# Last norms moved into the next stage, and a drain written out engine by engine

**Profiler page.** One profiled execution on the slowest core, in us unless ns is written; L12 is line 12 of the kernel. 1 busy time (PEld: TensorE's weight loads), 2 busy tenths in 40 slices (PEclk: granted clock), 3 DMA queues, 4 the chain that ended last, 5 costly groups with the idle time before them and its releaser, 6 DMA issues. The chain is left out here.

```text
span 2029.7 us, 60826 instructions
## 1 busy us (share of the span) xinstructions
PE 1886.9 (93%) x23634; PEld 1257.2 (62%) x23634; DVE 1589.9 (78%) x3047; ACT 1610.3 (79%) x4069; POOL 1373.0 (68%) x2364
## 2 busy tenths in 40 slices
PE   5899999679999999999999999999999999999984
PEld 4456556446666666666666666666666666666662
DVE  5566777668888888888888888878888888888852
ACT  3676666358889888888889888888889888898874
POOL 0564554368877777787777777777777777777740
PEclk9899999889999999999999999999999999999998
DMA  4200000010000000001000010000100000000000
GB/s 124 83 1 1 2 1 1 1 44 2 7 18 24 28 7 8 18 6 46 7 7 18 2 50 7 8 7 13 50 8 7 5 15 7 7 7 2 8 7 26
DMA packets 53046, 35.15 MB, mean 17 GB/s; under 512 B 35716, under 2 KB 48392, under 8 KB 51992
## 3 DMA queue, kind: packets, MB, share of 16 engines
q1 hardware_dynamic: 50152, 29.00, 5.0%
q10 hardware_dynamic: 2608, 2.26, 0.4%
HBM read 23.88 MB, written 1.09 MB: 12 GB/s over the span
## 5 line engine op out<-in xcount | busy, mean ns | idle before, releaser
L1411 DVE TENSOR_TENSOR b_rot<-bank,tab 128x1024 f32<-128x1024 f32 x384 | 457.6, 1210 | 137.2 <-ACT b_sq L1289 136.3
L1556 POOL TENSOR_TENSOR b_qk<-b_rot 128x512 f32<-128x512 f32 x384 | 482.4, 1279 | 69.1 <-DVE b_rot L1411 69.0
L1317 ACT ACTIVATE b_pr<-bank,b_nb,b_rn 128x64 f32<-128x64 f32 x1536 | 461.3, 419 | 0.5 <-POOL b_nb L1593 0.5
L1081 PE MATMUL bank<-W,b_xT 128*128 128x512 f32 x768 | 411.1, 617 | 24.3 <-DVE b_rot L1411 16.0
L1159 PE MATMUL bank<-b_vo,b_zT 128*128 128x128 f32 x3072 | 358.9, 275 | 2.3 <-ACT b_gel L1325 2.3
L1159 PEld LDWEIGHTS bank<-b_vo,b_zT 128*128 128x128 f32 x3072 | 350.6, 192 | 3.9 <-issue 3.9
L1289 ACT ACTIVATE b_sq<-bank 128x512 f32<-128x512 f32 x384 | 225.8, 588 | 120.9 <-PE bank L1081 118.1
L1095 PEld LDWEIGHTS bank<-ident,b_qk 128*128 128x128 f32 x1536 | 184.5, 141 | 170.4 <-issue 152.9
L643 POOL TENSOR_TENSOR pr<-pr,rinv 128x128 f32<-128x128 f32 (+3 forms) x256 | 175.0, 722 | 141.6 <-DVE rinv L866 141.6
L1095 PE MATMUL bank<-ident,b_qk 128*128 128x128 f32 x1536 | 236.5, 277 | 7.1 <-POOL b_qk L1585 4.2
L1569 POOL TENSOR_TENSOR b_nt<-b_rn 128x32 f32<-128x32 f32 (+2 forms) x294 | 70.7, 241 | 238.5 <-DVE b_rn L1441 223.1
(11 more groups left out here) (175 smaller groups left out, 3018.6 us busy)
## 6 DMA issues: line engine op xcount, KB each, us to landing
W<-in_L_ffn_Wqkv SPq DMA_DIRECT2D x6, 1536.0 KB, 7.0
bias<-bias_rows SPq DMA_DIRECT2D x4, 1024.0 KB, 9.6
W<-in_L_ffn_Wo SPq DMA_DIRECT2D x6, 512.0 KB, 7.1
b_xs<-y SPq DMA_DIRECT2D x24, 128.0 KB
b_xs<-y SPq DMA_DIRECT2D x24, 127.0 KB
out<-x SPq DMA_DIRECT2D x4, 256.0 KB, 2.4
WF<-in_L_ffn_W SPq DMA_DIRECT2D x3, 341.0 KB
b_WF_odd<-in_L_ffn_W SPq DMA_DIRECT2D x3, 341.0 KB
```

What stands on the lines that cost most here:

```text
L1081: pe.matmul(PJ[j % 2][:, :], xT[:, WIN + t * P:WIN + (t + 1) * P], cols(W, i, WSZ, O_QKV + 512 * j, 512), start=True, stop=True).then_inc( ...
L1317: last = act.activation(pr[:, t % 2, q, e, :], SC[e][:, 2 * WIN * q:2 * WIN * (q + 1)], ACT.Exp, bias=nb[:, e, q:q + 1], scale=rn[:, t, h: ...
L1411: dve.tensor_tensor(rot2[:, j, :, :].rearrange("p k (h d) -> p k h d", d=DH), PJ[j % 2][:, :].rearrange("p (h d) -> p h d", d=DH).unsqueez ...
L1556: pool.tensor_tensor(halves(qk[:, t % 2, j, :]), halves(rot2[:, j, 0, :]), halves(rot2[:, j, 1, :])[:, :, ::-1, :], ALU.add).then_inc(adde ...
```

**Starting point.**

- time, median of 3 runs: 2028.32 us (2027.79 to 2029.08)
- span of the profiled execution: 2029.7 us
- TensorE (PE) busy: 1886.9 us, 93%
- VectorE (DVE) busy: 1589.9 us, 78%
- ScalarE (ACT) busy: 1610.3 us, 79%
- GpSimd (POOL) busy: 1373.0 us, 68%
- mean granted TensorE clock: 0.984

**Reference program.**

```python
x = x + attention_fwd(layernorm(x), ...)      # ends in layernorm(out @ Wo, g, b)
x = x + ffn_stack(layernorm(x), ...)

def ffn_stack(x, ...):
    for i in range(6):
        x = attn_layer(shift_tokens(x), Wqkv[i], q_scale[i], k_scale[i], Wo[i]) + x
        x = ffn_layer(shift_tokens(x), ln_g[i], ln_b[i], W1[i], b1[i], W2[i], b2[i]) + x
    return x

def shift_tokens(t):                          # second half of the features: from the token before
    a, s = split(t, 2, -1)
    return concat([a, pad(s, one row before)[:, :-1]], -1)

def attn_layer(x, Wqkv, qs, ksc, Wo):         # 16 heads of 64, windows of 32, look one window back
    q, k, v = split(x @ Wqkv, 3, -1)
    q, k = rotary(l2norm(q) * qs, l2norm(k) * ksc)
    return softmax(q @ k.T * 8 + window_mask) @ v @ Wo

def ffn_layer(x, g, bln, W1, b1, W2, b2):
    a, gate = split(layernorm(x) * g + bln @ W1 + b1, 2, -1)   # 341 wide each
    return a * gelu(gate) @ W2 + b2
```

**Modification.** Stage A ends after the last tile's copy; what is left of batch 3's norms (`r` from 4 to 11) runs in the first eight slots of stage B on VectorE. The slots stop after batch 23, and each engine has a drain of its own. The FFN of the last but one batch uses the score banks, the chunks of the last batch three pairs of banks. The shifted rows are fetched tile by tile, with 11 transfers a batch for 3. The FFN of the last layer adds into `x`, to which GpSimd has added `y` before, and SyncE stores from within the stage.

```diff
-    LAST = PAIRS * (NB - 1) + WO_AT + 12
+    LAST = PAIRS * (NB - 1) + WO_AT + NT
...
                 for b in range(NB):
-                    out_norm(b, g - WO_AT - PAIRS * b)
+                    r = g - WO_AT - PAIRS * b
+                    if b < NB - 1 or r < NORM_LATE:
+                        out_norm(b, r)
...
+    def ffn_banks(i, k):
+
+        pair = (OB, PJ, TR)[k] if i == LAST else SC if i == LAST - 1 else OB
+        return pair[1], pair[0]
...
-        for i in range(BATCHES + 3):
+        for i in range(BATCHES):
             for t in range(NT):
                 slot(i, t)
...
+                if (i, t) == (NB - 1, 0):
+                    pe.wait_ge(late_norm, LATE_NORM_STEPS)
                 pe.transpose(OB[1][:, 0:P], y_cols(i, t * P, P), ident[:, :]).then_inc(xt_mm, 1)
...
+            def drain():
+
+                end = TILES * DEPTH + NT
+                mask_scores(LAST, 2, True)
+                scores(LAST, 2, (0, 1, 2, 3, 4, 5, 6, 7))
+                for j in range(4):
+                    turn_qk(LAST, 3, j, True)
+                    if j == 1:
+                        expand(LAST - 2, 2, TILES * DEPTH, True)
+                attend(LAST, 0, (LAST - 2, 2), None, True)
+                mix(LAST, 1, True)
+
+                mask_scores(LAST, 3, True)
+                scores(LAST, 3, (0, 1, 2, 3, 4, 5, 6, 7))
+                contract(LAST - 2, end, True)
+                attend(LAST, 1, None, None, True)
+                mix(LAST, 2, True)
+
+                pe.wait_ge(yd, LAST - 1)
+                turn_xn(LAST - 1, end)
+                attend(LAST, 2, None, None, True)
+                mix(LAST, 3, True)
+                expand(LAST - 1, 0, TILES * DEPTH, True)
+                attend(LAST, 3, None, None, True)
+                expand(LAST - 1, 1, end, True)
+                expand(LAST - 1, 2, end, True)
+                contract(LAST - 1, end, True)
+
+                pe.wait_ge(yd, LAST)
+                turn_xn(LAST, end)
+                for k in range(3):
+                    expand(LAST, k, end, True)
+                contract(LAST, end, True)
...
             def add_ffn(i):
                 dve.wait_ge(y2_mm, i + 1)
                 rows = y_cols(i, 0, NTOK)
+                if i >= BATCHES - NB:
+                    dve.wait_ge(summed, i - (BATCHES - NB) + 1)
+                    rows = x_cols(i)
                 dve.tensor_tensor(rows, OB[1][:, :], rows, ALU.add).then_inc(yd, 1)
...
+                late = NORM_LATE + NT * i + t
+                if late < NORM_PIECES:
+                    out_norm(NB - 1, late)
                 if live(i):
                     rotate(i, t, 0)
...
+                row_sums(LAST, 3)
+                copy_z(LAST, 2)
+                turn_p(LAST, 3)
+                add_attention(LAST, 2)
+                copy_z(LAST, 3)
+                gate(LAST - 1, 0)
+                add_attention(LAST, 3)
+                gate(LAST - 1, 1)
+                seeds(BATCHES + 1, 0)
+                gate(LAST - 1, 2)
+                add_ffn(LAST - 1)
+                for k in range(3):
+                    gate(LAST, k)
+                add_ffn(LAST)
...
+            def sum_x(i):
+
+                pool.wait_ge(resid, NT * i + NT)
+                pool.tensor_tensor(x_cols(i), x_cols(i), y_cols(i, 0, NTOK), ALU.add).then_inc(summed, 1)
...
             def shift_y(i):
 
-                wait(sp, resid, NT * i + NT)
                 wait(sp, xnd, i)
-                rows = lambda s: y_cols(i, 0, NTOK, s).rearrange("p (t n) -> p t n", n=P)
-                sp.dma_start(xs[:, :, 0:DH], rows(slice(0, P))[:, :, 0:DH]).then_inc(xs_ld, 16)
-                sp.dma_start(xs[1:P, :, DH:P], rows(slice(0, P - 1))[:, :, DH:P]).then_inc(xs_ld, 16)
-                sp.dma_start(xs[0:1, 1:NT, DH:P], rows(slice(P - 1, P))[:, 0:NT - 1, DH:P]).then_inc(xs_ld, 16)
+                for t in range(NT):
+                    wait(sp, resid, NT * i + t + 1)
+                    rows = y_cols(i, t * P, P)
+                    sp.dma_start(xs[:, t, 0:DH], rows[:, 0:DH]).then_inc(xs_ld, 16)
+                    sp.dma_start(xs[1:P, t, DH:P], rows[0:P - 1, DH:P]).then_inc(xs_ld, 16)
+                    if t + 1 < NT:
+                        sp.dma_start(xs[0:1, t + 1, DH:P], rows[P - 1:P, DH:P]).then_inc(xs_ld, 16)
+
+            def store(i):
+
+                sp.wait_ge(yd, i + 1)
+                b = i % NB
+                sp.dma_start(out[b].rearrange("(t p) d -> p t d", p=P), x[:, NT * b:NT * (b + 1), :]).then_inc(stored, 16)
...
-        @block.vector
-        def _(dve):
-            for b in range(NB):
-                rows = x[:, NT * b:NT * (b + 1), :]
-                dve.tensor_tensor(rows, rows, y[:, NTOK * b:NTOK * (b + 1)].rearrange("p (t n) -> p t n", n=P),
-                                  ALU.add).then_inc(sum_ok, 1)
```

More of the change, by code:

```diff
@@ L1 @@
 from contextlib import ExitStack
+from itertools import count
 import numpy as np
@@ L94, in build @@
         tab = keep("tab", [P, 2 * TSZ])
+        att = keep("att", [P, NT, P])
+        og = keep("og", [P, P])
+        stats = keep("stats", [P, TILES, 6])
+        mv = keep("mv", [P, TILES, 2])
+        rs = keep("rs", [P, TILES])
+        rt = keep("rt", [P, 3, TILES])
+        w_read, x_ob, b_sum = (ctx.enter_context(nc.semaphore("a_" + n)) for n in (
+            "wo_copied", "ob_added", "residual_added"))
+        norm = (x, y, att, og, stats, mv, rs, rt, w_read, x_ob, b_sum)
         tab_base = keep("tab_base", [P, NT, 4, DH])
@@ L97, in build @@
         with ExitStack() as front:
-            stage_a(nc, front, banks, ins, bias_rows, x, ident, identb, masks, y, W, WF, tab, tab_base)
+            stage_a(nc, front, banks, ins, bias_rows, x, ident, identb, masks, y, W, WF, tab, tab_base, norm)
         with ExitStack() as back:
-            stage_b(nc, back, banks, ins, out, x, ident, identb, masks, y, W, WF, tab, tab_base)
+            stage_b(nc, back, banks, ins, out, x, ident, identb, masks, y, W, WF, tab, tab_base, norm)
 def wait(eng, sem, value):
@@ L128 @@
 ATTN_DMAS = 2 + 2
+SHIFT_DMAS = 3 * NT - 1
 def load_ffn(eng, a, WF, sem, layer):
@@ L189 @@
 SEED_STEPS = 3
+NORM_LATE, NORM_PIECES = 4, 12
+LATE_NORM_STEPS = 10 + 2 * RSQRT_STEPS - 2
 POOL_NEWTON = 4
@@ L192, with output_norm, moments, inverse_deviation @@
 NORM_STEPS = 3 + RSQRT_STEPS + 1
-def stage_a(nc, ctx, banks, a, bias_rows, x, ident, identb, masks, y, W, WF, tab, tab_base):
+def output_norm(dve, step, x, y, att, og, stats, mv, rs, rt, w_read, x_ob, b_sum):
+    def moments(lo):
+        for t in range(lo, lo + NT):
+            last = dve.bn_aggr(mv[:, t, :], stats[:, t, :])
+        step(last)
+        step(dve.tensor_scalar(rt[:, 2, lo:lo + NT], mv[:, lo:lo + NT, 1], EPS, None, ALU.add))
+    def inverse_deviation(lo, first, end):
+        cols = slice(lo, lo + NT)
+        for make in rsqrt_steps(dve, rt[:, 2, cols], rs[:, cols], rt[:, 0, cols], rt[:, 1, cols])[first:end]:
+            step(make())
+    def out_norm(b, r):
+        xb = x[:, b * NT:(b + 1) * NT, :]
+        if 1 <= r <= NT:
+            dve.wait_ge(w_read, NT * b + r)
+            step(dve.bn_stats(stats[:, r - 1, :], att[:, r - 1, :]))
+        if r == 4:
+            moments(0)
+        if r == 5:
+            for t in range(NT):
+                last = dve.scalar_tensor_tensor(att[:, t, :], att[:, t, :], mv[:, t, 0:1], og[:, :],
+                                                ALU.subtract, ALU.mult)
+            step(last)
+            inverse_deviation(0, 0, 2)
+        if r == 6:
+            inverse_deviation(0, 2, RSQRT_STEPS)
+        if r == 7:
+            dve.wait_ge(x_ob, b + 1)
+            for t in range(NT):
+                last = dve.scalar_tensor_tensor(xb[:, t, :], att[:, t, :], rs[:, t:t + 1], xb[:, t, :],
+                                                ALU.mult, ALU.add)
+            last.then_inc(b_sum, 1)
+        if r == 8:
+            dve.wait_ge(b_sum, b + 1)
+            for t in range(NT):
+                last = dve.bn_stats(stats[:, NT + t, :], xb[:, t, :])
+            step(last)
+        if r == 9:
+            moments(NT)
+            inverse_deviation(NT, 0, 2)
+        if r == 10:
+            inverse_deviation(NT, 2, RSQRT_STEPS)
+        if r == 11:
+            for t in range(NT):
+                c = b * NTOK + t * P
+                last = dve.tensor_scalar(y[:, c:c + P], xb[:, t, :], mv[:, NT + t, 0:1],
+                                         rs[:, NT + t:NT + t + 1], ALU.subtract, ALU.mult)
+            step(last)
+    return out_norm
@@ L197, in sb, with stage_a @@
+def stage_a(nc, ctx, banks, a, bias_rows, x, ident, identb, masks, y, W, WF, tab, tab_base, norm):
+    _, _, att, og, stats, mv, rs, rt, w_read, x_ob, b_sum = norm
     def sb(name, shape, dt=F32):
@@ L577, in stage_a @@
         "q_copied", "k_copied", "pT_copied_act", "pT_copied_dve", "o_copied", "pnT_copied"))
```

(133 more changed lines are left out.)

6 lines of the change are left out of this document (removed).

**Forecast.** TensorE was taken as nearly always busy in the long middle, idling at the seam and the end. Gains of 8 + 4 + 5.5 + 3 + 4 = 24.5 us off 2028.32 gave 2004 us, range 1996 to 2013.

**Outcome.** Run time went down by 1.3%.

| | before | after |
|---|---|---|
| time, median | 2028.05 us of 4 runs | 2000.04 us of 4 runs |
| ratio, 95% interval | 1 | 0.9866 (0.9849 to 0.9884) |
| span of the profiled execution | 2029.7 us | 2002.7 us |
| mean granted TensorE clock | 0.984 | 0.985 |

The change took 1.34% off, about 27 us.

A forecast was written before the change was run, and what follows sets the result against it.

The forecast's parts named there:

- The middle does not change; eleven transfers for three could slow it, at 2052 us.: Long middle, TensorE nearly always busy: left alone by the change; if eleven small transfers per batch land later, about 2052 us.
- The strongest way to the slower side: Middle: moments of all 24 batches wait about 2 us more, reaching TensorE, costing 48 us; slower given 0.04.
- At the seam 8 us are won and 2 paid, because most of the moved norms hide in the first slots.: Between the stages: 9.95 us of batch 3's norms spread over the first eight slots; 8 us gain, 2 paid.
- Most should hide: First slots of stage two: VectorE busy 14.36 of 20 us, GpSimd 16.87, TensorE idles too, so most moved norms cost nothing.
- The last attention add comes 4 us sooner.: End: row sums before the copy, batch 22's FFN in other banks and behind the attention; 4 us earlier than 1985.43.
- The shift shrinks by 5 to 6 us.: End, last attention add to moments, 10.8 us: three tiles shifted before, two small transfers remain, 5 us; 5 to 6 saved.
- The FFN's chunks back to back save 3 us.: End, last FFN, 14.05 us: expansions in three pairs of banks no longer wait for the previous gate; about 3 saved.
- The closing sum and its block are worth 4 us.: Very end: the 2.50 us sum and step into a further block fall away, three of four stores earlier; about 4.

**Why the prediction was right, and which steps missed.**

The forecast was 2004 us (1996 to 2013), by 24.5 us won; measured were 2000.04 us, inside the range. The main cause of the outcome is the drain, the end of the kernel behind the last of the second stage's 96 slots (a slot is the work on one tile of tokens): with the seam between the two stages undone and the drain kept, the kernel took 2008.92 us against 2030.4, and in the traces the path from the slots' end to the end of the kernel fell from 89.12 to 66.25 us, 22.9 us of the 27.0 won. The sum came out because its errors offset each other: it counted 8 us for the seam, where the traces of before and after give 5.2, and 16.5 for the drain, which gave 22.9. Part of the drain's surplus in the traces is luck: 1.8 us come from a clock that fell in one execution and not in the other.

- *The middle does not change; eleven transfers for three could slow it, at 2052 us.* It did not change: 84 slots took 1358.60 us before and 1358.84 after, and 1359.10 with the three transfers put back. The strongest way to the slower side is refuted.
- *At the seam 8 us are won and 2 paid, because most of the moved norms hide in the first slots.* The step that failed. The sum counts 8, so the 2 are either off the 9.95 us of norms already or left out of it. The second stage began 10.6 us sooner after the last output tile, but the first twelve slots paid 5.4 in the trace of the kernel after. "Most should hide" was read from a window of the fill (the first slots, in which the pipeline of tiles is not yet full) at 440 to 460 us of the kernel before. The first six pieces, which stand in the fill, did hide (their six slots took 82.50 us for 82.52), but the last two stood in the seventh and eighth slot. In the seventh TensorE was busy 13.54 of 13.84 us in the kernel before, and VectorE's rotation came without a pause after its reciprocal. There the pieces went straight onto the path, and part of them was stretched by GpSimd (two steps of 0.16 us took 0.90 and 0.97). With the pieces moved to the first six slots both slots were back at 13.85 and 14.38 us, and the nine small steps cost 2.7 us in the fifth instead; the time was 2000.73 us, a ratio to before of 0.9856 for 0.9866, which is no difference that the intervals part. By the traces the rest of the 5.4 goes with the clock: in a kernel with the same pieces in the same slots, whose clock did not fall there, the twelve slots paid 1.5 us, and in three others, where it fell, 3.8 to 5.1.
- *The last attention add comes 4 us sooner.* 6.9 in the traces, of which 1.8 are not the change's. The drain up to its first attention add took 14.08 us at a clock of 0.88 before and 12.28 at 1.00 after, and 14.25 at 0.88 in the kernel that has the changed drain and the old seam. That leaves 5.1. With the order of attention and FFN put back on three engines the kernel took 2008.01 us and the last add came 4.5 us later, so the 4 were nearly right.
- *The shift shrinks by 5 to 6 us.* About right: 10.78 us became 4.26, 6.5 less, and with the whole-batch transfers put back the kernel took 2009.15 us, 6 more by the ratios. The reason given, that the whole batch is shifted where two small transfers would do, was not what the rows show: 6.91 of the 10.78 us passed in the issue of the smallest transfer, of 0.8 KB.
- *The FFN's chunks back to back save 3 us.* 5.5 in the traces, where the clock and the banks act together. With one pair of banks again the stretch took 10.73 us at a clock of 1.00, for 14.05 at 0.70 before and 8.59 at 0.81 after; with the three pairs but the whole-batch shift it took 9.16 at 0.76. So the banks are worth 2.1 to 4.9 us, and the time of the kernel with one pair, 2004.72 us, is within the intervals of the changed one. What the sum had left out is the clock. In the kernel before TensorE was busy 4.81 of the 17 us from 1986 to 2003, and the lower level was granted for 17.1 us from 1997 on; after, it worked 5.45 of the 9.14 us ahead of this FFN, and the lower level lasted 3.4 us. With the whole-batch shift put back it lasted 17.1 us again, so the shorter shift has a part in it.
- *The closing sum and its block are worth 4 us.* 3.5 in the traces; this was not tried by itself.

**What to carry to other kernels.**

In a kernel whose middle is bound by one engine, look at its two ends: here 89 us of drain fell into five stretches, and four of them were shortened without touching the middle. Work moved off a seam into later slots was free here in some slots of the fill, but not in every one, and not in two slots behind it in which TensorE had been busy nearly all the time; read every slot that is to hold a piece, not one window of the fill. Before a difference between two traces is put down to the change, compare the granted clock of the two stretches: a single fall of the clock was worth 1.8 us here. And a waiting time that ends at a transfer is to be split into issue and landing before it is put down to bytes.

**What was not expected of the hardware.**

- A transfer of 0.8 KB (one partition, three pieces of 256 bytes), issued right behind two of 128 and 127 KB, held SyncE for 6.85 to 7.06 us in each of the 24 batches of the kernel before (6.91 in the last); the same row moved one piece at a time, behind two of 32 and 31.8 KB, held it 0.53 to 1.00 us in the 72 issues of the kernel after. Whether the shape or the two transfers ahead made it long was not tried. The Trainium skill's "Perfetto Trace Analysis", section "DMA Instruction — HWDGE (DVE, Sync)", says that such a span covers the wait for the descriptor generator's lock and its work and not the moving of data. These traces agree in so far as the moments began 2.1 us after the end of that issue, not with it; no run here parts the lock from the work.
- VectorE's steps on 4 elements with two inputs in SBUF stretched from 0.16 to about 1 us next to a GpSimd operation and ended with it. The Trainium skill's "SBUF — State Buffer", section "Who interferes with whom", says that a VectorE instruction with two SBUF inputs contends with a GpSimd instruction that reads SBUF, that what they share is an exclusive lock, and that the order of issue decides which of them blocks; the traces agree, 0.90, 0.97 and 1.03 us beside GpSimd's 1.04, and each ended 0.02 us after the GpSimd step that had begun before it. The four scalings of 128 elements at 501.64 took 2.58 us for 1.11 in the kernel before, GpSimd being at the same scaling of the keys from 501.84 on.
- The same matmuls of the last FFN took 9.11, 7.61, 7.03 and 5.86 us in four kernels, at mean clocks of 0.70, 0.76, 0.81 and 1.00. In the two kernels with the whole-batch shift the lower level lasted 17.1 us, after TensorE had been busy 1.32 and 1.92 of the 6 us ahead of the fall; in the kernel after it was busy 3.57 of the 6 us ahead of it, and the lower level lasted 3.4 us. With one pair of banks and the same short shift no fall came in that FFN at all, so what TensorE does ahead does not settle it alone.
